# Attention state folded into the output weights ahead of the projection, and block-wise statistics

## The edit

The block-diagonal state is multiplied with the centred output weights (`fold`), for which it is also computed turned (`turned`: value by key instead of key by value). The softmaxed query is split into `q_hi`, `q_lo` and projected with the folded weights; `attend_channels` and the split of its result go. The value bias enters by a product of its own (`bias_product`). The folded weights are scaled and split per block of channels, so the split of the old output weights goes too. The attention output with tokens on partitions stays, one block of channels at a time, and its statistics are taken per block (eight of 128 channels instead of four of 256).

```diff
             def state_sum(c):                                     # TensorE
+                    mm = pe.matmul(bank[:, TURN_BANK[c], 0:P], raw_v[:, k, c * P:(c + 1) * P],
+                                   xe[:, k, c * P:(c + 1) * P], start=k == 0, stop=k == KC - 1)
+                mm.then_inc(turned_full, 1)
...
+            def bias_product():
+                for c in range(KC):
+                    mm = pe.matmul(bank[:, BV_BANK, c * C:(c + 1) * C], bv_turned[:, c, :], o_gain[:, c, :],
+                                   start=True, stop=True)
+                mm.then_inc(bv_full, 1)
+            def fold(c):
+                pe.wait_ge(turned_done, c + 1)
...
+                pe.matmul(bank[:, FOLD_BANK[c], 0:C], state_turned[:, c, :], o_gain[:, c, :],
+                          start=True, stop=True).then_inc(fold_full, 1)
+            def attend(c):
+                pe.wait_ge(state_done, c + 1)
...
+                    pe.wait_ge(out_read, c)                       # c == 1
+                for t in range(OWN):
+                    pe.matmul(bank[:, OUT_BANK[t // 2], (t % 2) * C + c * P:(t % 2) * C + (c + 1) * P],
+                              q_chan[:, c, t * P:(t + 1) * P], state[:, c, :], start=True, stop=True).then_inc(
+                                  out_full, 1)
+            def project(c, t):
+                pe.wait_ge(q_lo_done, KC)
+                pe.wait_ge(o_w_hi, c + 1)
+                pe.wait_ge(o_w_lo, c + 1)
+                for w, a in ((w_hi, q_hi), (w_lo, q_hi), (w_hi, q_lo)):
...
             state_sum(0)                                          # order on TensorE
             x_by_e(1, 1)
+            bias_product()
+            attend(0)
+            fold(0)
             state_sum(1)
-            attend_channels(0)
-            attend_tokens(0)
-            attend_channels(1)
-            attend_tokens(1)
-            for j in range(2):
-                project_out(j)
+            project(0, 0)
+            fold(1)
+            for t in range(1, OWN):
+                project(0, t)
+            attend(1)
+            for t in range(OWN):
+                project(1, t)
             warm(9, GATE_BANK)
...
-            act.wait_ge(centred, KC)                              # ScalarE
-            a.activation(w_hi[:, O_W:O_W + PIECE], o_gain[:].rearrange("p k c -> p (k c)"), ACT.Copy).then_inc(
-                o_w_hi, 1)
...
                 a.activation(q_chan[:, c, :], bank[:, QT_BANK[c], :], ACT.Copy).then_inc(qT_out, 1)
+                a.activation(q_hi[:, c, :], bank[:, QT_BANK[c], :], ACT.Copy).then_inc(q_hi_done, 1)
             xe_copy(1)
+            act.wait_ge(bv_full, 1)
+            act.wait_ge(q_w_lo, 1)
+            a.activation(raw_q[:], bank[:, BV_BANK, :], ACT.Copy).then_inc(bv_out_done, 1)
+            fold_high(0)
             f_split_hi(3)
-            for c in range(KC):
-                act.wait_ge(oT_full, c + 1)
-                a.activation(o_hi[:, c, :], bank[:, OT_BANK[c], :], ACT.Copy).then_inc(oT_hi, 1)
+            fold_high(1)
             ln_root("o0")
...
+            def turned_out(c):                                    # VectorE
+                v.tensor_tensor(state_turned[:, c, :], bank[:, TURN_BANK[c], 0:P], same_head,
+                                ALU.mult).then_inc(turned_done, 1)
+            def fold_out(c):
+                dve.wait_ge(fold_full, c + 1)
+                if c == 0:
+                    dve.wait_ge(bv_out_done, 1)
+                v.scalar_tensor_tensor(out=folded[:, c, :], in0=bank[:, FOLD_BANK[c], 0:C],
+                                       scalar=k_sum[:, c, 3:4], in1=bv_out[:, c, :], op0=ALU.mult,
+                                       op1=ALU.add).then_inc(fold_done, 1)
+            def fold_low(c):
+                dve.wait_ge(o_w_hi, c + 1)
+                at = slice(O_W + c * C, O_W + (c + 1) * C)
+                v.tensor_tensor(w_lo[:, at], folded[:, c, :], w_hi[:, at].bitcast(F32), ALU.subtract).then_inc(
+                    o_w_lo, 1)
+            def q_low(c):
+                v.tensor_tensor(q_lo[:, c, :], bank[:, QT_BANK[c], :], q_hi[:, c, :].bitcast(F32),
+                                ALU.subtract).then_inc(q_lo_done, 1)
+            def o_stats(c):
+                for t in range(OWN):
+                    dve.wait_ge(out_full, c * OWN + 2 * (t // 2) + 2)
+                    last = v.bn_stats(o_stat[:, t, c, :],
+                                      bank[:, OUT_BANK[t // 2], (t % 2) * C + c * P:(t % 2) * C + (c + 1) * P])
...
-            dve.wait_ge(o_w_hi, 1)                                # order on VectorE
-            v.tensor_tensor(w_lo[:, O_W:O_W + PIECE], o_gain[:].rearrange("p k c -> p (k c)"),
-                            w_hi[:, O_W:O_W + PIECE].bitcast(F32), ALU.subtract).then_inc(o_w_lo, 1)
...
+            turned_out(0)
+            state_out(0)
             for c in range(KC):
-                state_out(c)
-            o_low(0)
+                q_low(c)
+            fold_out(0)
+            fold_low(0)
             o_stats(0)
+            turned_out(1)
+            state_out(1)
+            fold_out(1)
+            fold_low(1)
+            o_stats(1)
             ln_var("o0")
-            o_low(1)
-            o_stats(1)
             ln_norm("o0")
             ln_var("o1")
             residual(0)
```

More of the change, by code:

```diff
@@ L83, in layer_kernel @@
         state = sb("state", [P, KC, P])
+        state_turned = sb("state_turned", [P, KC, P])
         o_gain = sb("o_gain", [P, KC, C])
         o_bias = sb("o_bias", [P, KC, P])
-        o_hi = sb("o_hi", [P, KC, TOK], F32R)
-        o_lo = sb("o_lo", [P, KC, TOK], F32R)
+        q_hi = sb("q_hi", [P, KC, TOK], F32R)
+        q_lo = sb("q_lo", [P, KC, TOK], F32R)
         f_hi = sb("f_hi", [P, KC, TOK], F32R)
@@ L99, in layer_kernel @@
         mv = sb("mv", [P, 16, 2])
+        o_stat = sb("o_stat", [P, OWN, KC, 6])
         root = sb("root", [P, 5, 16])
@@ L128, in layer_kernel @@
         g_chan = raw_k[0:E, :]
+        bv_turned = raw_k[:, 0:KC * P].rearrange("p (k d) -> p k d", k=KC)
+        bv_out = raw_q[:].rearrange("p (k c) -> p k c", k=KC)
+        folded = raw_o
         out_chan = x_const.rearrange("p t c -> p (t c)").rearrange("p (k n) -> p k n", n=TOK)
@@ L133, in layer_kernel @@
         b_k, ln_g, ln_b = col_c[:, 0:KC], col_c[:, KC:2 * KC], col_c[:, 2 * KC:3 * KC]
+        bv_col = col_c[:, 3 * KC + KC * E:4 * KC + KC * E]
         gate_w = col_c[:, 3 * KC:3 * KC + KC * E].rearrange("p (k e) -> p k e", e=E)
@@ L144, in layer_kernel @@
         XE_BANK = ((3, 0), (4, 6))
-        STATE_BANK = (3, 0)
         QT_BANK = (1, 2)
-        OT_BANK = (5, 7)
+        TURN_BANK, STATE_BANK = (3, 4), (0, 6)
+        BV_BANK, FOLD_BANK = 5, (7, 5)
         OUT_BANK = (0, 3)
@@ L176, in layer_kernel @@
         bv_done = sem("bv_done")
-        oT_full, oT_hi, oT_lo = sem("oT_full"), sem("oT_hi"), sem("oT_lo")
+        turned_full, turned_done = sem("turned_full"), sem("turned_done")
+        q_hi_done, q_lo_done = sem("q_hi_done"), sem("q_lo_done")
+        bv_full, bv_out_done = sem("bv_full"), sem("bv_out_done")
+        fold_full, fold_done = sem("fold_full"), sem("fold_done")
+        out_read = sem("out_read")
         out_full = sem("out_full")
@@ L372, in state_sum @@
                     pe.wait_ge(xe_out, c * KC + k + 1)
+                    mm = pe.matmul(bank[:, TURN_BANK[c], 0:P], raw_v[:, k, c * P:(c + 1) * P],
+                                   xe[:, k, c * P:(c + 1) * P], start=k == 0, stop=k == KC - 1)
+                mm.then_inc(turned_full, 1)
+                for k in range(KC):
                     mm = pe.matmul(bank[:, STATE_BANK[c], 0:P], xe[:, k, c * P:(c + 1) * P],
@@ L375, in state_sum @@
                 mm.then_inc(state_full, 1)
+            def bias_product():
+                pe.wait_ge(bv_done, 2 * KC)
+                pe.wait_ge(centred, KC)
+                pe.wait_ge(eT_act, KC)
+                for c in range(KC):
[4 more added lines that the diff above has]
+                pe.wait_ge(turned_done, c + 1)
+                pe.wait_ge(eT_dve, KC)
+                if FOLD_BANK[c] == BV_BANK:
+                    pe.wait_ge(bv_out_done, 1)
+                pe.matmul(bank[:, FOLD_BANK[c], 0:C], state_turned[:, c, :], o_gain[:, c, :],
+                          start=True, stop=True).then_inc(fold_full, 1)
             def q_turn():
@@ L386, in q_turn @@
                     mm.then_inc(qT_full, 1)
-            def attend_channels(c):
-                pe.wait_ge(qT_out, c + 1)
+            def attend(c):
+                pe.wait_ge(qT_out, KC)
                 pe.wait_ge(state_done, c + 1)
[L391 to L398, removed]
-                    for c in range(KC):
-                        mm = pe.matmul(bank[:, OUT_BANK[t // 2], (t % 2) * C + c * P:(t % 2) * C + (c + 1) * P],
-                                       q_chan[:, c, t * P:(t + 1) * P], state[:, c, :], start=True, stop=True)
```

(36 more changed lines are left out.)

## What the kernel has to compute

```python
q = jax.nn.softmax(q, axis=-1)                        # q, k, v: linear maps of layernorm(x), 16 heads of 16
k = jax.nn.softmax(k, axis=-2)
state = jnp.einsum('bhnd,bhne->bhde', k, v)
out = jnp.einsum('bhnd,bhde->bhne', q, state)
out = out.transpose(0, 2, 1, 3).reshape(b, n, c)      # c = 256
mu = out.mean(-1, keepdims=True)
var = out.var(-1, keepdims=True)
out = (out - mu) * jax.lax.rsqrt(var + EPS) * ln_g + ln_b
x = x + out @ Wo.T + bo
x = x + ffn(layernorm(x))     # sigmoid router, top 4 of 16 experts; sum of w_e * (relu(x Wu_e)^2) Wd_e; shared expert
```

## Baseline

| | before |
|---|---|
| median of 3 runs, us | 124.39 (123.68 to 124.61) |
| profiled execution, us | 124.18 |
| its span on the slowest core (5), us | 122.4 |
| spans of the eight cores, us | 116.3 to 122.4 |
| busy PE, PEld (weight load) | 85%, 72% |
| busy DVE, ACT, POOL | 68%, 41%, 30% |
| the chain that ended last: PE, DVE, DMA, ACT | 57%, 20%, 12%, 5% of the span |

### Profiler output for the unedited kernel

One profiled execution on the slowest core, in us unless ns is written; L12 is line 12 of the kernel. 1 busy time (PEld: TensorE's weight loads), 2 busy tenths in 40 slices (PEclk: granted clock), 3 DMA queues, 4 the chain that ended last, 5 costly groups with the idle time before them and its releaser, 6 DMA issues.

```text
span 122.4 us, 1650 instructions; the slowest of 8 cores (116.3 to 122.4 us)
## 1 busy us (share of the span) xinstructions
PE 104.3 (85%) x566; PEld 87.9 (72%) x566; DVE 83.6 (68%) x204; ACT 50.7 (41%) x104; POOL 37.1 (30%) x35
## 2 busy tenths in 40 slices
PE   6912999979999799699999990199999999999990
PEld 6901679869996598599976770178888888888860
DVE  0827969996994789952899220489999776677621
ACT  4115637096363244255892830155564441111100
POOL 0004090713994144000062440047576540000000
PEclk9998559999999999999999999559999999999999
DMA  3799994000005310500004219982936200000004
GB/s 130 111 289 179 328 336 181 8 0 0 0 0 174 107 70 0 171 0 0 0 0 98 90 14 96 383 344 50 356 137 244 99 0 0 0 0 0 0 0 171
DMA packets 4071, 12.74 MB, mean 104 GB/s; under 512 B 592, under 2 KB 720, under 8 KB 3680
## 3 DMA queue, kind: packets, MB, share of 16 engines
q1 hardware_dynamic: 4032, 12.62, 34.2%
q10 hardware_dynamic: 32, 0.03, 0.1%
HBM read 12.09 MB, written 0.56 MB: 103 GB/s over the span
## 4 chain that ended last, share of the span: by engine, by line
PE 57%; DVE 20%; DMA 12%; ACT 5%; issue 2%; SPq 1%; DVEq 0%; ACTq 0%
PE bank L502 18%; PE bank L458 17%; PE bank L362 6%; DMA raw_k<-weights 5%; DMA xn<-g_dram 5%; PE bank L291 4%; PE bank L281 2%; PE bank L354 2%; DVE root L746 2%; PE bank L432 2%; DVE x_tok L846 1%; DMA g_dram<-raw_k 1%; ACT e_chan L584 1%; DVE x_tok L1023 1%; PE bank L273 1%
## 5 line engine op out<-in xcount | busy, mean ns | idle before, releaser
L1036 POOL TENSOR_TENSOR w_lo<-raw_f,w_hi 128x512 fp32r<-128x512 f32 x20 | 26.2, 1311 | 44.5 <-ACT w_hi L600 44.5
L631 ACT ACTIVATE xT_hi<-bank 128x512 fp32r<-128x512 f32 x20 | 12.0, 599 | 28.5 <-DVE bank L937 28.4
L458 PE MATMUL bank<-f_hi,w_hi 128*128 128x512 f32 (+1 forms) x46 | 13.8, 382 | 5.6 <-DVE bank L937 5.5
L944 DVE TENSOR_TENSOR xT_lo<-bank,xT_hi 128x512 fp32r<-128x512 f32 x20 | 13.5, 681 | 2.8 <-ACT xT_hi L631 2.8
L458 PEld LDWEIGHTS bank<-f_hi,w_hi 128*128 128x128 f32 x46 | 8.1, 194 | 7.6 <-issue 6.6
L458 PE MATMUL bank<-f_hi,w_lo 128*128 128x512 f32 (+1 forms) x46 | 13.4, 372 | 0.0
L458 PE MATMUL bank<-f_lo,w_hi 128*128 128x512 f32 (+1 forms) x46 | 13.3, 372 | 0.0
L502 PE MATMUL bank<-xT_hi,w_hi 128*128 128x512 f32 x40 | 13.0, 404 | 0.0
L502 PE MATMUL bank<-xT_lo,w_hi 128*128 128x512 f32 x40 | 12.6, 392 | 0.1
L502 PE MATMUL bank<-xT_hi,w_lo 128*128 128x512 f32 x40 | 12.6, 392 | 0.0
L600 ACT ACTIVATE w_hi<-raw_f 128x512 fp32r<-128x512 f32 x20 | 12.3, 622 | 0.0
(11 more groups left out here) (140 smaller groups left out, 171.8 us busy)
## 6 DMA issues: line engine op xcount, KB each, us to landing
raw_f<-weights SPq DMA_DIRECT2D x10, 512.0 KB, 6.2
e_tok<-g_dram SPq DMA_DIRECT2D x2, 1024.0 KB, 7.6
x_tok<-x SPq DMA_DIRECT2D x4, 256.0 KB, 5.1
xn<-g_dram SPq DMA_DIRECT2D x1, 1024.0 KB, 6.0
xn<-g_dram SPq DMA_DIRECT2D x1, 768.0 KB, 8.5
out<-x_tok SPq DMA_DIRECT2D x2, 256.0 KB, 2.1
row_c<-rows SPq DMA_DIRECT2D x1, 392.0 KB, 8.0
raw_k<-weights SPq DMA_DIRECT2D x1, 256.0 KB, 6.7
```

The lines of the kernel that those rows point to most:

```text
L458: mm = pe.matmul(bank[:, HID_BANKS[j % len(HID_BANKS)], tokens], w[:, at:at + P], a[:, k, tokens], start=n == 0, stop=n == 3 * KC - 1)
L631: a.activation(y_hi[:, j % HB, :], y, ACT.Copy).then_inc(y_hi_done, 1)
L944: v.tensor_tensor(y_lo[:, j % HB, :], bank[:, Y_BANKS[j % YR], :], y_hi[:, j % HB, :].bitcast(F32), ALU.subtract).then_inc(y_lo_done, 1)
L1036: g.tensor_tensor(w_lo[:, f_columns(j)], f_raw(j), w_hi[:, f_columns(j)].bitcast(F32), ALU.subtract).then_inc(f_w_lo, 1)
```

## Forecast, written ahead of the run

The prediction took a chain mostly through VectorE, from state to first residual, to bound the kernel; its steps put the residual near 48.6 us, 2.2 later, and it forecast 126.7 us, within 124.9 to 128.8.

## Timing with the edit

Run time went up by 2.6%.

| | before | after |
|---|---|---|
| median, us | 124.44 | 129.22 (127.57 to 130.0, 4 runs) |
| ratio after / before | | 1.0256 (95%: 1.0182 to 1.0329) |
| profiled execution, its span, us | 124.18, 122.4 | 128.93, 127.1 |
| busy DVE, us | 83.6 | 83.1 |
| busy PE, us | 104.3 | 109.0 |

The change made the kernel slower. The ratio is taken from the two fastest of five runs (127.57 and a fifth of 127.37), while the median also holds three slower ones, in which some cores had a mean granted clock of 0.916 where these two show 0.932 at the lowest; put on 124.4 us the ratio gives 127.6.

What follows compares the result with a forecast made beforehand.

Steps and rivals of the forecast that it cites:

- The residual bounds what follows, so a delay passes through to the end: Behind the first residual, router, broadcast and experts keep their old order, so a later residual delays the end by as much.
- Extra products in TensorE's queue delay the first fold: First fold waits behind about 0.45 us extra state product, two bias and four attention products (about 0.9 us each).
- Some 3 us of additional VectorE work lengthen the way: Before the first residual, VectorE's turned states, scaled folds, low parts and eight statistics add some 3 us; idle absorbs little.
- The strongest case for the other side: Extra VectorE work falls into waits, dropped splits give back 1.05 us, time ends at 123.2 us; no chance of its own.
- The exposed logarithm and exponential: After the last statistics, logarithm (0.29 us) and exponential (somewhat less), formerly hidden behind VectorE work, stand exposed before the residual.
- That collision: Before the residual, a GpSimd split of 1.29 us, which small VectorE operations sit out, may add or spare half a microsecond.
- The sum: Fold 0 leaves TensorE at 40.65 us, block 1's statistics end at 46.5, residual starts near 48.6, 2.2 later than before.
- Clock: TensorE idles longer before the new tokens come, which could cost clock; no size given.

## Looking back

### Why the direction was right, and what the sum had wrong

**Main cause.** The fold lengthens the serial way from the attention state to the first residual, and all later work hangs on that residual. From the first state product to that residual it grew from 10.61 to 13.53 us. With TensorE's clock held by filler matmuls the changed kernel still took 126.77 us against 124.06, so 2.7 of the 2.92 us reached the end. With the statistics put back as they were and no waits for GpSimd, the fold alone made the way 12.09 us and the time 125.38, where the old kernel, cleared of the same waits, took 9.12 and 121.79.

**Second cause.** The longer way leaves TensorE idle for 3.2 us instead of 1.4 ahead of the new tokens. Then the granted clock fell to 1.2 GHz, and the stretch to the gate's exponential took 10.19 us instead of 7.98, on five cores in full. Twenty filler matmuls instead of nine removed the fall. The old kernel with nearly no filler showed it as well, with an unchanged way, and took 127.04 us against 124.06. What the fall costs the changed kernel over its runs stays open, between about 0.4 us (by the two ratios, 1.0256 and 1.0221) and 2.1 us (by the medians, 129.22 over 124.44 and 126.77 over 124.06). In the profiled execution the 2.21 us reached the end of the slowest core, as its wait for the router's broadcast gave only 0.18 us back.

**Step by step.**

- *The residual bounds what follows, so a delay passes through to the end:* right for the slowest core, by 2.7 us of 2.92 with the clock kept; two cores of the changed kernel without the clock's fall waited 1.5 and 1.3 us less for the router's broadcast than before. It also held the other way: three GpSimd splits moved out of the way shortened the old kernel's way by 1.49 us, and the turn of the new tokens came 1.79 us earlier after the first state product; the time fell by 1.8 (121.79 against 123.63).
- *Extra products in TensorE's queue delay the first fold:* right, the largest term, and well sized (the first fold was to leave TensorE 4.89 us after the first state product, and left after 5.05). From the first state product to the first scaled fold pass 5.07 us, where the old kernel had its second state after 3.29. The bias product is 0.86 of this 1.78: with it left out the way was that much shorter.
- *Some 3 us of additional VectorE work lengthen the way:* right in kind, far too large as a reason. In the raw profiles the stretch from there to the last statistics took 4.83 us for 4.84, but the old stretch held 0.75 us in which VectorE sat out a GpSimd split, and took 4.09 with that split moved. So the stretch is 0.74 us longer on an equal footing. VectorE was busy in it for 3.46 us against 3.87, or 3.12 without the time it was held: some 0.3 us of work more, since the output's split fell away. The forecast's sum was right here, with 5.85 us from the end of the first fold to the end of the last statistics, for 5.80. The strongest case for the other side, that the extra work falls into waits, held in part and did not save the ends (its 123.2 us should have read 123.3, 1.05 below 124.39).
- *The exposed logarithm and exponential:* right in kind, the term too small. The forecast gave 2.1 us from the last statistics to the residual; it took 2.68, for 1.72 before. Of this 0.78 is one 128x2 operation that took 0.95 us instead of 0.17 while GpSimd split weights. That collision was named, as half a microsecond either way. The old kernel had paid 0.75 for its own in the same stretch, so the net growth, 0.96, is almost all exposed work: 0.91 us from the last statistics to the end of the exponential, of which 0.29 aggregates the variances, which the forecast had not named.
- *The sum:* 12.84 us of way forecast (residual at 48.6, from 35.76), 13.53 measured; 0.58 of the missing 0.69 lies behind the last statistics.
- *Clock:* named as a risk and given no price. In the stretch behind the residual it was worth 2.2 us. The forecast of 126.7 us is close to the 126.77 that the changed kernel takes with its clock kept, and below the 127.6 that the ratio gives; the plain median, 129.22, lies above the range's end of 128.8. The closeness is partly luck: 126.77 stands against an old kernel at 124.06 on that chip, not 124.4, and the sum was short by 0.69 us of way and had nothing for the clock.

**On the collisions.** In the cases looked at here, a small VectorE operation with all its operands in SBUF ended with a GpSimd `tensor_tensor` of about 1.27 us or up to 0.15 us behind it, and where that was moved, the operation was short (0.16 to 0.29 us). The statistics and residuals, which read PSUM, were not held: the first two residuals took 0.86 us beside GpSimd and 0.88 without. The Trainium skill, "SBUF — State Buffer", section "Who interferes with whom", says that VectorE and GpSimd share a pair of ports under an exclusive lock, which a VectorE operation with two SBUF inputs, or in a 2-port mode, needs, and that the later one waits to the other's end. The trace agrees with that rule (0.95 us instead of 0.17).

### What to carry to other kernels

An algebraic fold that saves a split of the data moves work onto the path of the weights; count what the first folded product has to wait for in its engine's queue, before counting busy time. When a path ahead of a matmul stage gets longer, lengthen the filler that bridges it by the same time, or the clock can take a second toll, as here on five to six of eight cores. And look for operations of 128x2 numbers that take a microsecond: moving another engine's independent work off their moment was worth 1.4% in the old kernel here, with nothing removed. Two stretches of equal length can hide such a wait in one of them.

### What the runs showed of the hardware that was not expected

- The clock fell after 3.2 us of idle TensorE on some cores and not on others of the same run: on core 5 the turn of the tokens took 1.97 us, on cores 3 and 4 1.09, after the same gap. With the statistics put back and 17 filler matmuls it fell on two of eight cores after a gap of 1.96 us.
- With the clock's fall or the longer way alone the kernel loses nearly the same (ratios 1.0223 and 1.0221), and with both the ratio was only 1.0256. In the profiled execution, of 128.93 us, both are there in full on the slowest core (2.92 us of way and 2.21 of clock, in a span that is 4.7 us longer). Why the ratio does not show the sum was not tried.
